# GpSimd takes over the smoothing of the activations of batches 1 to 3 in the first quantised linear of a four-layer decoder kernel

## The chip, the cores and the metric

One core of one Trainium2 chip. The metric is the device time of one execution in microseconds (us), the median of several runs; lower is better. Before the change: 349.69 us, median of 3 runs (348.36 to 349.85).

## The reference

Four residual layers on x (4 batches x 256 tokens x 256): a quantised gated linear pair, a mixture of 8 experts, an attention over a context, and a mixture of 32 experts. The change lies in the first layer, in the first of its two quantised linears (x is the normalised input, 256 x 256 per batch; w is `fside`, 256 x 256 per batch):

```python
def _smooth_quant_linear(x, w):
    amax_x = jnp.max(jnp.abs(x), axis=0)
    amax_w = jnp.max(jnp.abs(w), axis=0)
    s = jnp.sqrt(jnp.maximum(amax_x, EPS) / jnp.maximum(amax_w, EPS))
    s = jnp.maximum(s, EPS)
    xs = x / s
    ws = w * s
    x_scale = jnp.maximum(jnp.max(jnp.abs(xs), axis=-1, keepdims=True), EPS) / QMAX
    w_scale = jnp.maximum(jnp.max(jnp.abs(ws), axis=-1, keepdims=True), EPS) / QMAX
    x_q = jnp.clip(jnp.round(xs / x_scale), -QMAX, QMAX)
    w_q = jnp.clip(jnp.round(ws / w_scale), -QMAX, QMAX)
    return x_q @ w_q.T * x_scale * w_scale.T

def _expert_forward(xe, guw, dw):          # one batch
    h = _smooth_quant_linear(xe, guw)      # the linear of this change
    gate, up = jnp.split(h, 2, axis=-1)
    return _smooth_quant_linear(jax.nn.silu(gate) * up, dw)
...
x = x + jnp.tanh(g_xattn[0]) * _L0_xattn_ref(_layernorm(x, axis=-1), fside_BxS2xS2_0, ctx_1024)
```

## The kernel before

The four batches go through the quantised linear one behind the other; a batch's activations and weights lie as four rows of 256 in each partition (`xw[:, b, 0:2]` activations, `xw[:, b, 2:4]` weights). TensorE spreads 1/s and s over the partitions into a PSUM bank, ScalarE copies the row of s to SBUF (`rowk`) for batches 1 to 3, GpSimd multiplies the weights of these batches by it, and VectorE multiplies the activations by the row of 1/s straight from PSUM (for batch 0 both). VectorE then finds the four maxima of each partition over both products, makes the scales (`row_scales`), and ScalarE scales and rounds the rows. VectorE clips to bfloat16 (`quantise`), TensorE transposes, VectorE clips from PSUM (`keep_turned`), and TensorE multiplies. The order on VectorE is fixed by the list of calls: `scale_batch` 0, 1, 2, `quantise` 0, `scale_batch` 3, `quantise` 1, `keep_turned` 0, `row_scales` 3, and so on. The later layers start when the quantised pair has been added to x.

Of the kernel before, what the change touches and what calls it, by code (L numbers as in the profile page):

```python
# [6 lines left out]
ALU = mybir.AluOpType  # L7
# [7 lines left out]
P = 128  # L15
B, S, D = 4, 256, 256
NT = B * S // P
TPB = S // P
DC = D // P
C = 128  # L20
# [71 lines left out]
def program(nc, x, fside, ctxt, g_x, g_f, rw0, gu0, dn0a, dn0b, wqk, bqk, rw1, ebias, w1, consts, out):  # L92
    with ExitStack() as ctx:
        def sb(name, shape, dt=F32):
            return ctx.enter_context(nc.sbuf_tensor(name, shape, dt))

        def sem(name):
            return ctx.enter_context(nc.semaphore(name))
# [7 lines left out]
        bank = [ctx.enter_context(nc.psum_tensor(f"bank{i}", [P, 512], F32)) for i in range(8)]  # L106
# [14 lines left out]
        ln = sb("ln", [P, NT, D])  # L121
# [108 lines left out]
        early = Taken(LATE * W1, SPACE)  # L230
# [3 lines left out]
        xw = early(B, 4, D)  # L234
# [4 lines left out]
        sg = early(B, TPB, C)  # L239
        aq = early(B, TPB, C)  # L240
        yq = early(2, TPB, D)
        rowk = early(B, D)
        qk = early(B, 2, S)
        ex = early(B, 2, S)
        att = early(B, 2, S)
# [40 lines left out]
        dve_chain = sem("dve_chain")  # L286
# [18 lines left out]
        rowk_kept = sem("rowk_kept")  # L305
# [84 lines left out]
        def after(eng, s, value):  # L390

            if not (isinstance(value, int) and value <= 0):
                eng.wait_ge(s, value)

        def load_table(engine, table, F, first, least, most):

            n = min(AHEAD, F.pairs - first)
            _, values = nc.values_load_multi_w_load_instructions(table[0:1, first:first + n], engines=[engine], min_val=least,
                                                                 max_val=most, skip_runtime_bounds_check_because=CLAMPED)
            return {first + i: v for i, v in enumerate(values)}  # L400
# [53 lines left out]
        @block.gpsimd  # L454
        def _(pool):
            nc.gpsimd.memset(expo[:], -0.5).then_inc(pool_ready, 1)
            pool.wait_ge(pool_ready, 1)

            def root(dst, src, n):
                return nc.gpsimd.tensor_tensor(dst, src, expo[:].to_broadcast([P, n]), ALU.pow)  # L460

            def norm_root(layer, b):
                pool.wait_ge(stats_ready, layer * B + b + 1)
                at = slice(TPB * b, TPB * b + TPB)
                root(rstd0[:, at], var[:, at], TPB).then_inc(rstd_ready, 1)

            def norm_roots(layer):
                for b in range(B):
                    norm_root(layer, b)

            def smooth_root(n, cols):
                pool.wait_ge(ratio_ready, n)
                root(ratio[:, 1, cols], ratio[:, 0, cols], cols.stop - cols.start).then_inc(root_ready, 1)

            def packed_rows(F):

                f = F.f
                pool.wait_ge(tokens_known, f + 1)
                pool.wait_ge(ln_out[f], 16 * B)
                for j in range(F.packed):  # L480

                    after(pool, t_xT_psum[f], j - RING + 1)
                    nc.gpsimd.indirect_dma_start(  # L483
                        xg[:, j % RING, :], None, ln_rows[f],
                        bass.IndirectOffsetOnAxis(ap=token_i[:, j:j + 1], axis=0)).then_inc(in_xg[f][j % RING], 16)
                pool.wait_ge(results_known, f + 1)
                for j in range(F.packed):

                    pool.wait_ge(t_y[f], j + F.n)
                    nc.gpsimd.indirect_dma_start(  # L490
                        results[f], bass.IndirectOffsetOnAxis(ap=result_i[:, j:j + 1], axis=0),
                        xy[:, D * j:D * j + D], None).then_inc(y_out[f], 16)

            norm_roots(0)
            smooth_root(1, slice(0, B * DC))

            def weight_products(rnd, b, width, src):
                pool.wait_ge(rowk_kept, rnd * (B - 1) + b)
                nc.gpsimd.tensor_tensor(xw[:, b, 2:4, 0:width], src, rowk[:, b:b + 1, 0:width].to_broadcast([P, 2, width]),
                                        ALU.mult).then_inc(products_ready, 1)  # L500

            def gated(b):
                pool.wait_ge(qsilu, b + 1)
                nc.gpsimd.tensor_tensor(aq[:, b, :, :], sg[:, b, :, :], hq[:, b, :, C:2 * C], ALU.mult).then_inc(a_ready, 1)

            for b in range(1, B):
                weight_products(0, b, D, fs[:, b, :, :])
            gated(0)
            gated(1)
            gated(2)  # L510
            smooth_root(2, FIRST_HALF)
            gated(3)
            smooth_root(3, SECOND_HALF)
            weight_products(1, 1, C, cx[:, 1, :, :])
            weight_products(1, 2, C, cx[:, 2, :, :])
            weight_products(1, 3, C, cx[:, 3, :, :])

            def add_quantised(b):
                pool.wait_ge(yq_ready, b + 1)
                for t in range(TPB):  # L520
                    n = TPB * b + t
                    nc.gpsimd.tensor_tensor(xr[:, n, :], xr[:, n, :], yq[:, b % 2, t, :], ALU.add).then_inc(x_done, 1)  # L522

            add_quantised(0)
            add_quantised(1)
            add_quantised(2)
            norm_roots(1)
            packed_rows(F0)
            norm_roots(2)
            norm_roots(3)  # L530
            packed_rows(F1)

        @block.scalar
        def _(act):
# [40 lines left out]

            def keep_row(rnd, b, width):
                act.wait_ge(rows_ready, rnd * B + b + 1)
                at = S + C if rnd else D
                nc.scalar.copy(rowk[:, b, 0:width], bank[4 * rnd + b][:, at:at + width]).then_inc(rowk_kept, 1)

            def round_rows(rnd, b, width):
                act.wait_ge(qscale_ready, rnd * B + b + 1)
# [20 lines left out]
            for b in range(1, B):  # L603
                keep_row(0, b, D)
# [13 lines left out]
            gate_silu(3)  # L618
            divide_attention(3)
            keep_row(1, 1, C)  # L620
            round_rows(1, 0, C)
            keep_row(1, 2, C)
# [148 lines left out]
        def _(dve):  # L771
            chain = [0]

            def tick(ins):

                chain[0] += 1
                ins.then_inc(dve_chain, 1)
                return chain[0]

            def link(ins):  # L780

                dve.wait_ge(dve_chain, tick(ins))
# [64 lines left out]
            def col_max(dst, src):  # L847
                return nc.vector.tensor_reduce(dst, src, AX_X, ALU.max, apply_absolute_value=True)  # L848
# [35 lines left out]
            def rows_of_scales(rnd, b, width):  # L884
                at = S if rnd else 0
                return bank[4 * rnd + b][:, at:at + 2 * width].rearrange("p (k w) -> p k w", k=2)

            def scale_acts(rnd, b, width, acts):

                dve.wait_ge(rows_ready, rnd * B + b + 1)  # L890
                if b:
                    dve.wait_ge(rowk_kept, rnd * (B - 1) + b)
                rows = rows_of_scales(rnd, b, width)
                return tick(nc.vector.tensor_tensor(xw[:, b, 0:2, 0:width], acts, rows[:, 0:1, :].to_broadcast([P, 2, width]),  # L894
                                                    ALU.mult))

            def scale_first_weights(rnd, width, weights):
                rows = rows_of_scales(rnd, 0, width)
                return tick(nc.vector.tensor_tensor(xw[:, 0, 2:4, 0:width], weights, rows[:, 1:2, :].to_broadcast([P, 2, width]),
                                                    ALU.mult))  # L900

            def row_scales(rnd, b):

                dve.wait_ge(dve_chain, last_max[rnd, b])
                link(nc.vector.tensor_scalar(qsc[:, b, :], amq[:, b, :], Q_EPS, 1.0 / QMAX, ALU.max, ALU.mult))  # L905
                nc.vector.reciprocal(qrc[:, b, :], qsc[:, b, :]).then_inc(qscale_ready, 1)  # L906

            def find_maxima(rnd, b, width, products):
                if b:
                    dve.wait_ge(products_ready, rnd * (B - 1) + b)  # L910
                dve.wait_ge(dve_chain, products)
                last_max[rnd, b] = tick(col_max(amq[:, b, :], xw[:, b, :, 0:width]))

            def quantise(rnd, b, width):
# [52 lines left out]
                return ln[:, TPB * b:TPB * b + TPB, :]  # L967

            def scale_batch(rnd, b, width, acts, weights=None, scales=True):
                products = scale_acts(rnd, b, width, acts)  # L970
                if b == 0:
                    products = scale_first_weights(rnd, width, weights)
                elif scales:
                    row_scales(rnd, b - 1)
                find_maxima(rnd, b, width, products)
# [857 lines left out]
```

## Time and profile before

| | before |
|---|---|
| time, median of 3 | 349.69 us |
| profiled execution: its time / its span | 349.18 us / 347.3 us |
| busy: PE, DVE, ACT, POOL | 306.0, 229.8, 180.9, 120.5 us |
| share of the chain that ended last: PE, DVE, DMA, ACT, POOL | 72%, 12%, 5%, 3%, 2% |

PE is TensorE, DVE is VectorE, ACT is ScalarE and POOL is GpSimd. The span is the time on the chip from the first instruction to the last in the profiled execution. The chain is followed back from the last instruction, at each step to what released it. The stage of the change lies between 23 and 46 us of the span.

### The profile page before, as it was taken

Reading aid. Unit: us, or ns where it says so; the run is one execution under the profiler, and the core shown is the slowest. Engines: PE = TensorE matmul, PEld = TensorE weight load, DVE = VectorE, ACT = ScalarE, POOL = GpSimd, SP = SyncE. Lnnn points to the kernel's source line nnn. Section 1 sums busy time; section 2 is a strip of 40 time slices with the busy share of each in tenths; the row PEclk is TensorE's granted clock in tenths of the full one; section 3 lists DMA queues with packets and bytes.
Section 4 is the critical chain, followed back from the end, with each engine's and each line's share of the span. In section 5 each row is a group of like instructions: output and inputs, shape, how many; then the busy total and the mean of one; then the engine's idle time right before and its main releaser. Section 6 shows DMA issues by size and latency. Waiting matters only on the chain.

```text
span 347.3 us, 6113 instructions
## 1 busy us (share of the span) xinstructions
PE 306.0 (88%) x1592; PEld 243.6 (70%) x1592; DVE 229.8 (66%) x786; ACT 180.9 (52%) x538; POOL 120.5 (35%) x136
## 2 busy tenths in 40 slices
PE   1994767899989999999989259999999999999996
PEld 1783655598857777788767225588888787878874
DVE  4899988847362333342586486368888878768756
ACT  3768837672236454556166600267667567765310
POOL 1114233600444333443122002656553046665500
PEclk9998756999999999999999756599999999999999
DMA  8793000389322211113994000323222012222297
GB/s 245 241 411 157 0 0 3 96 385 362 96 62 62 60 32 61 62 59 115 414 430 150 30 0 15 93 78 87 80 76 63 0 59 81 93 92 77 92 335 270
DMA packets 15312, 44.51 MB, mean 128 GB/s; under 512 B 3120, under 2 KB 9520, under 8 KB 14640
## 3 DMA queue, kind: packets, MB, share of 16 engines
q1 hardware_dynamic: 9200, 30.67, 23.2%
q0 software_dynamic: 4608, 12.59, 11.4%
q10 hardware_dynamic: 1472, 0.87, 1.0%
q8 instruction: 15, 0.25, 0.3%
q14 instruction: 17, 0.14, 0.2%
HBM read 34.68 MB, written 9.44 MB: 127 GB/s over the span
## 4 chain that ended last, share of the span: by engine, by line
PE 72%; DVE 12%; DMA 5%; issue 3%; ACT 3%; POOL 2%; SPq 1%; DVEq 0%; ACTq 0%; POOLq 0%
PE bank L1369 56%; PE bank L1366 12%; DMA space<-results 3%; PE bank L1698 2%; DMA space<-in_ctxt 2%; PE bank L1614 2%; PE bank L1685 1%; POOL xr L522 1%; DVE space L894 1%; DVE amq L848 1%; SPq L436 1%; DVE space L932 1%; DMA results<-space,result_i 1%; ACT ln L553 1%; DVE qsc L905 1%
## 5 line engine op out<-in xcount | busy, mean ns | idle before, releaser
L1369 PE MATMUL bank<-space 128*128 (+4 forms) x650 | 160.0, 387 | 2.7 <-DVE space L925 1.4
L1369 PEld LDWEIGHTS bank<-space 128*128 128x128 f32 (+1 forms) x650 | 110.5, 186 | 27.4 <-issue 3.8
L483 POOL DMA_INDIRECT space<-ln_rows,token_i x48 | 45.7, 952 | 83.6 <-PE bank L1366 34.2
L1224 DVE SCALAR_TENSOR_TENSOR space<-space,keep,bank 128x256 f32 x86 | 41.3, 480 | 40.0 <-PE bank L1369 24.2
L1366 PE MATMUL bank<-cst,space 128*128 128x128 f32 (+1 forms) x285 | 54.4, 287 | 12.9 <-DMA space<-in_ctxt 7.3
L490 POOL DMA_INDIRECT results<-space,result_i x48 | 46.7, 973 | 54.7 <-DVE space L1224 54.4
L1366 PEld LDWEIGHTS bank<-cst,space 128*128 128x128 f32 (+1 forms) x285 | 38.6, 148 | 25.5 <-issue 11.8
L695 ACT ACTIVATE space<-space 128x128 f32<-128x128 f32 x71 | 22.1, 311 | 41.8 <-DVE space L1244 41.8
L1244 DVE TENSOR_SCALAR space<-bank 128x256 f32<-128x256 f32 x71 | 30.2, 426 | 15.4 <-PE bank L1369 12.8
L653 ACT COPY space<-space 128x256 f32 x86 | 35.5, 413 | 1.3 <-ACT space L647 0.8
L701 ACT COPY space<-bank 128x128 f32<-128x128 f32 (+1 forms) x86 | 24.7, 288 | 18.6 <-PE bank L1366 18.0
L647 ACT COPY space<-bank 128x256 f32<-128x256 f32 x48 | 18.1, 376 | 24.1 <-PE bank L1366 24.0
L1369 PE MATMUL bank<-space,lnT 128*128 128x256 f32 (+1 forms) x128 | 29.9, 366 | 0.0
L1236 DVE SCALAR_TENSOR_TENSOR space<-space,own 128x128 f32<-128x128 f32 x63 | 22.1, 350 | 4.1 <-issue 2.2
L553 ACT ACTIVATE ln<-xr,nmr,rstd 128x256 f32<-128x256 f32 x32 | 17.3, 593 | 14.0 <-DVE nmr L843 14.0
L1369 PEld LDWEIGHTS bank<-space,lnT 128*128 128x128 f32 x128 | 22.1, 190 | 2.8
L460 POOL TENSOR_TENSOR rstd<-var,expo 128x2 f32<-128x2 f32 x16 | 11.4, 710 | 34.3 <-DVE var L840 34.3
L1369 PE MATMUL bank<-zero 128*128 128x512 bf16 x45 | 16.1, 489 | 0.8 <-ACT attT L631 0.8
L584 ACT ACTIVATE space<-space,magic,qrc 128x256 f32<-128x256 f32 (+1 forms) x32 | 14.8, 536 | 2.0 <-DVE qrc L906 1.9
L695 ACT ACTIVATE space<-bank 128x176 f32<-128x176 f32 (+1 forms) x31 | 9.3, 301 | 8.1 <-PE bank L1369 7.5
L823 DVE BATCH_NORM_STATS2 stats<-xr 128x6 f32<-128x256 f32 x32 | 12.0, 416 | 1.8 <-DMA xr<-in_x 1.6
L1236 DVE SCALAR_TENSOR_TENSOR space<-space,own,bank 128x176 f32<-128x176 f32 x23 | 9.1, 395 | 4.4 <-ACT space L695 2.0
(199 smaller groups left out, 389.5 us busy)
## 6 DMA issues: line engine op xcount, KB each, us to landing
space<-in_w SPq DMA_DIRECT2D x1, 6528.0 KB, 19.8
space<-in_w SPq DMA_DIRECT2D x1, 6144.0 KB, 19.2
space<-results SPq DMA_DIRECT2D x8, 512.0 KB, 7.6
space<-in_gu SPq DMA_DIRECT2D x1, 3520.0 KB, 11.6
ln_rows<-ln SPq DMA_DIRECT2D x8, 256.0 KB, 10.6
space<-results SPq DMA_DIRECT2D x8, 256.0 KB, 5.1
space<-in_dn0a SPq DMA_DIRECT2D x1, 1408.0 KB, 15.5
xr<-in_x SPq DMA_DIRECT2D x4, 256.0 KB, 6.2
```

The costliest lines, as they stand in the source:

```text
L483: nc.gpsimd.indirect_dma_start(xg[:, j % RING, :], None, ln_rows[f], bass.IndirectOffsetOnAxis(ap=token_i[:, j:j + 1], axis=0)).then_inc(i ...
L490: nc.gpsimd.indirect_dma_start(results[f], bass.IndirectOffsetOnAxis(ap=result_i[:, j:j + 1], axis=0), xy[:, D * j:D * j + D], None).then_ ...
L553: nc.scalar.activation(ln[:, t, :], xr[:, t, :], ACT.Identity, bias=nmr[:, t:t + 1], scale=rstd[:, t:t + 1]).then_inc(normed, 1)
L647: nc.scalar.copy(xy[:, D * (i + 1):D * (i + 2)], bank[i % 2][:, 0:D]).then_inc(t_xT_kept[F.f], 1)
L653: nc.scalar.copy(xT[:, s % 2, :, :].rearrange("p c s -> p (c s)"), xy[:, bass.ds(tiles[s] + D, D)]).then_inc(t_xT[f], 1)
L695: nc.scalar.activation(sil[:, s % 2, 0:hidden], src, ACT.Silu).then_inc(t_silu[f], 1)
L701: nc.scalar.copy(hT[:, s % 2, 0:F.h_chunks, :], bank[2 + s % 2][:, 0:P * F.h_chunks].rearrange("p (c s) -> p c s", c=F.h_chunks)).then_inc ...
L1224: nc.vector.scalar_tensor_tensor(out_tile, out_tile, keep[:, s:s + 1], bank[6 + s % 2][:, 0:D], ALU.mult, ALU.add).then_inc(t_y[f], 1)
L1236: nc.vector.scalar_tensor_tensor(hid[:, s % 2, 0:hidden], sil[:, s % 2, 0:hidden], own[:, s:s + 1], up, ALU.mult, ALU.mult).then_inc(t_h[f ...
L1244: nc.vector.tensor_scalar(clip[:, s % 2, :], bank[4 + s % 2][:, 0:2 * F.hidden], ALPHA, -ALPHA, ALU.min, ALU.max).then_inc(t_clip[f], 1)
L1366: return nc.tensor.transpose(dst, src, idn)
L1369: return nc.tensor.matmul(dst, lhsT, rhs, start=start, stop=stop)
```

## The change

For batches 1 to 3 of the first linear, ScalarE copies both rows (1/s and s, 512 columns) to SBUF, GpSimd multiplies first the activations and then the weights of a batch, and VectorE's multiplication of the activations is gone. VectorE makes the scales of the batch before and then waits for GpSimd's second product before it looks for the maxima. Batch 0 and the second linear are as before.

```diff
-        rowk = early(B, D)
+        rowk = early(B, 2, D)
...
             def weight_products(rnd, b, width, src):
                 pool.wait_ge(rowk_kept, rnd * (B - 1) + b)
-                nc.gpsimd.tensor_tensor(xw[:, b, 2:4, 0:width], src, rowk[:, b:b + 1, 0:width].to_broadcast([P, 2, width]),
+                nc.gpsimd.tensor_tensor(xw[:, b, 2:4, 0:width], src, rowk[:, b, 1:2, 0:width].to_broadcast([P, 2, width]),
                                         ALU.mult).then_inc(products_ready, 1)
+
+            def act_products(b):
+                pool.wait_ge(rowk_kept, b)
+                nc.gpsimd.tensor_tensor(xw[:, b, 0:2, :], ln[:, TPB * b:TPB * b + TPB, :],
+                                        rowk[:, b, 0:1, :].to_broadcast([P, 2, D]), ALU.mult)
...
             for b in range(1, B):
+                act_products(b)
                 weight_products(0, b, D, fs[:, b, :, :])
...
             def keep_row(rnd, b, width):
                 act.wait_ge(rows_ready, rnd * B + b + 1)
-                at = S + C if rnd else D
-                nc.scalar.copy(rowk[:, b, 0:width], bank[4 * rnd + b][:, at:at + width]).then_inc(rowk_kept, 1)
+                if rnd:
+                    nc.scalar.copy(rowk[:, b, 1, 0:width], bank[4 + b][:, S + C:S + 2 * C]).then_inc(rowk_kept, 1)
+                else:
+                    nc.scalar.copy(rowk[:, b, :, :], bank[b][:].rearrange("p (k w) -> p k w", k=2)).then_inc(rowk_kept, 1)
...
             def find_maxima(rnd, b, width, products):
                 if b:
                     dve.wait_ge(products_ready, rnd * (B - 1) + b)
-                dve.wait_ge(dve_chain, products)
+                after(dve, dve_chain, products)
...
             def scale_batch(rnd, b, width, acts, weights=None, scales=True):
+                if b and not rnd:
+                    row_scales(0, b - 1)
+                    find_maxima(0, b, width, 0)
+                    return
                 products = scale_acts(rnd, b, width, acts)
```

## Rows read from the trace of the kernel before

**Rows 1.** Timeline of the stage: start us, duration us, engine, line, operation, out<-in, count

```profile
25.60 0.38 ACT L579 COPY space<-bank 128x256 f32<-128x256 f32 x1
...
26.05 3.72 POOL L499 TENSOR_TENSOR space<-space 128x512 f32<-128x512 f32 x3 [4.20 <-ACT space L579]
...
26.90 0.68 DVE L894 TENSOR_TENSOR space<-ln,bank 128x512 f32<-128x512 f32 x1
...
27.50 1.07 DVE L905 TENSOR_SCALAR qsc<-amq 128x4 f32<-128x4 f32 x1
...
31.83 0.68 DVE L918 TENSOR_SCALAR space<-space 128x1024 bf16<-128x1024 f32 x1
...
33.32 1.20 DVE L848 TENSOR_REDUCE amq<-space 128x4 f32<-128x1024 f32 x1
```

**Rows 2.** Line 905 alone: duration ns min/median/max, first and last start us, forms

```profile
L905 DVE TENSOR_SCALAR qsc<-amq x8: 157/170/1073, 27.5 to 56.7; 128x4 f32<-128x4 f32 x8
```

**Rows 3.** Line 631 alone, a copy of 512 columns by ScalarE

```profile
L631 ACT COPY attT<-bank x4: 587/600/619, 61.6 to 63.1; 128x512 f32<-128x512 f32 x4
```

## The prediction

> Between 23 and 46 us VectorE is the engine that sets the pace, and the chain of waits runs through its scales, maxima and clips; later stages start from its results, so a shift here should reach the end nearly whole.
>
> The change takes three products of 0.68 us from VectorE, 2.0 us in all [rows 1]. It gives GpSimd three more of 3.72 / 3 = 1.24 us each. Its first can start when ScalarE has copied 512 columns, about 0.60 us instead of 0.38 [rows 1, 3], so at about 26.3 us; six products then end one behind the other at 28.75 (weights of batch 1), 31.2 (batch 2) and 33.75 (batch 3). VectorE's maxima wait for these. Before, the maxima of batch 3 began at 33.32 us [rows 1], so even with nothing else they begin 0.4 us later.
>
> A second cost comes with it. A scale that takes 0.17 us as a rule took 1.07 us while GpSimd was multiplying [rows 1, 2]: it ended as GpSimd's second product did, at about 28.5 us. I read this as VectorE's operations from SBUF to SBUF waiting for the end of GpSimd's current product. GpSimd now multiplies without a break until 33.75. The scales of batch 1, due at 30.1, end at 31.3; the maxima of batch 2 end at 32.7; the first clip (0.68 us, at 31.83 before [rows 1]) then waits until 33.75 and ends at 34.4; the scales of batch 2 end at 34.8, and the maxima of batch 3 begin there. That is 34.8 - 33.3 = 1.5 us later than before; everything behind it keeps its order. Were the clip not to wait, it would be about 0.7 us.
>
> The strongest way in which it ends clearly slower: the longer pause of TensorE keeps its granted clock, already 0.56 between 30.7 and 37.1 us, low for some of the work behind it as well, which would bring 352.5 us.
>
> I forecast no change by the half-per-cent bound, on its slow side: 351.2 us, range 349.8 to 352.8; faster 0.05, within 0.5% 0.52, slower 0.43.

## The result, and the profile after

The kernel takes 351.29 us (median of 20 runs, 349.01 to 353.40) beside 349.34 us before (median of 20, 348.10 to 350.94). The ratio is 1.0052, with a 95% interval of 1.0033 to 1.0072: 1.2 to 2.5 us slower. The profiled execution of after took 349.59 us with a span of 347.7 us, near the fast end of its runs, so the cost is read from the stage and not from the span.

| | before | after |
|---|---|---|
| time, median of 20 | 349.34 us | 351.29 us |
| profiled execution: time / span | 349.18 / 347.3 us | 349.59 / 347.7 us |
| busy: PE, DVE, ACT, POOL | 306.0, 229.8, 180.9, 120.5 us | 304.3, 229.8, 182.1, 124.4 us |

VectorE has three products of 0.68 us less and is still busy for 229.8 us: an instruction that stands blocked is shown as busy, as the lengthened scales and clip in the lines below show.

The stage starts at a slightly different time in every execution. I therefore count from the start of the reciprocal that ends the smoothing scales, which the change does not touch. In the kernel before it stands at 22.99 us in the timeline (columns: start us, duration us, engine, line, operation, out<-in, count):

```profile
22.99 0.20 DVE L880 RECIPROCAL srs<-srs 128x8 f32<-128x8 f32 x1
```

The same timeline of the kernel after, for the stage. Line 587 is the copy to SBUF, 504 and 499 GpSimd's activation and weight products, 913 the scales, 856 the maxima, 926 the clip, 914 the reciprocal of the scales. Line 504 takes the place of VectorE's line 894 in [rows 1]; the others answer to lines 579, 499, 905, 848 and 918 there.

```profile
22.48 0.20 DVE L888 RECIPROCAL srs<-srs 128x8 f32<-128x8 f32 x1
...
25.09 1.22 ACT L587 COPY space<-bank 128x512 f32<-128x512 f32 x2
...
25.76 1.27 POOL L504 TENSOR_TENSOR space<-ln,space 128x512 f32<-128x512 f32 x1 [4.41 <-ACT space L587]
26.50 0.55 DVE L913 TENSOR_SCALAR qsc<-amq 128x4 f32<-128x4 f32 x1
...
26.99 1.26 POOL L499 TENSOR_TENSOR space<-space 128x512 f32<-128x512 f32 x1
...
28.21 1.27 POOL L504 TENSOR_TENSOR space<-ln,space 128x512 f32<-128x512 f32 x1
28.29 1.22 DVE L856 TENSOR_REDUCE amq<-space 128x4 f32<-128x1024 f32 x1 [1.02 <-POOL space L499]
...
29.44 1.27 POOL L499 TENSOR_TENSOR space<-space 128x512 f32<-128x512 f32 x1
29.54 1.19 DVE L913 TENSOR_SCALAR qsc<-amq 128x4 f32<-128x4 f32 x1
30.66 1.27 POOL L504 TENSOR_TENSOR space<-ln,space 128x512 f32<-128x512 f32 x1
30.77 0.18 DVE L914 RECIPROCAL qrc<-qsc 128x4 f32<-128x4 f32 x1
30.86 1.19 DVE L856 TENSOR_REDUCE amq<-space 128x4 f32<-128x1024 f32 x1
...
31.89 1.27 POOL L499 TENSOR_TENSOR space<-space 128x512 f32<-128x512 f32 x1
31.97 1.74 DVE L926 TENSOR_SCALAR space<-space 128x1024 bf16<-128x1024 f32 x1
...
33.63 0.16 DVE L913 TENSOR_SCALAR qsc<-amq 128x4 f32<-128x4 f32 x1
...
33.91 1.19 DVE L856 TENSOR_REDUCE amq<-space 128x4 f32<-128x1024 f32 x1
```

Three things are to be seen. VectorE waits 1.02 us for the weight product of batch 1. The scales of batch 1, 0.16 us when nothing blocks them, last 1.19 us and end at 30.73, as a product of GpSimd does (29.44 + 1.27 = 30.71). The clip, 0.68 us before [rows 1], lasts 1.74 us and ends 0.55 us after GpSimd's last product (31.89 + 1.27 = 33.16). Not all of VectorE's operations from SBUF to SBUF are held up: maxima that run while GpSimd multiplies last the 1.2 us that they always last, and the reciprocal of the scales at 30.77 lasts its 0.18 us.

So the maxima of batch 3 begin 33.91 - 22.48 = 11.43 us after the reciprocal, where they began 33.32 - 22.99 = 10.33 us after it [rows 1]: 1.10 us later. What came and went on VectorE up to there: three products less, about 0.60 us each in the sequence (-1.8); the wait for a product (+1.02); blocked instructions 0.38 + 1.02 + 1.06 = 2.46 us instead of the 0.90 us in [rows 1, 2] (+1.56). That makes +0.8 us; the remaining 0.3 us are small gaps, such as the scales, which now wait for the end of the maxima just ahead of them (26.50 = 25.25 + 1.25, 29.54 = 28.29 + 1.25), where a product used to start 1.1 us after the start of the maxima.

### The profile page after: what moved, and what is told of

The parts are those of the page before. It is cut to its first block, busy times and chain, and to the rows that moved or that the text cites. A ratio compares the mean times of both kernels' runs of the same rounds, so it can differ in the third digit from the quotient of the medians.

```text
span 347.7 us, 6107 instructions
## 1 busy us (share of the span) xinstructions
PE 304.3 (88%) x1592; PEld 242.3 (70%) x1592; DVE 229.8 (66%) x783; ACT 182.1 (52%) x538; POOL 124.4 (36%) x139
## 4 chain that ended last, share of the span: by engine, by line
PE 72%; DVE 12%; DMA 6%; ACT 4%; issue 2%; POOL 1%; SPq 1%; DVEq 0%; ACTq 0%; POOLq 0%
PE bank L1381 56%; PE bank L1378 12%; DMA space<-results 3%; PE bank L1710 2%; DMA space<-in_ctxt 2%; PE bank L1626 2%; DVE amq L856 1%; PE bank L1697 1%; ACT space L592 1%; SPq L436 1%; DVE space L933 1%; DVE space L940 1%; DVE space L926 1%; DMA results<-space,result_i 1%; ACT space L579 1%
## 5 line engine op out<-in xcount | busy, mean ns | idle before, releaser
L1381 PE MATMUL bank<-space 128*128 (+4 forms) x650 | 158.2, 384 | 2.4 <-DVE space L933 1.2
L1381 PEld LDWEIGHTS bank<-space 128*128 128x128 f32 (+1 forms) x650 | 109.2, 184 | 27.1 <-issue 3.5
L1378 PEld LDWEIGHTS bank<-cst,space 128*128 128x128 f32 (+1 forms) x285 | 39.3, 149 | 25.5 <-issue 11.4
L1381 PE MATMUL bank<-space,lnT 128*128 128x256 f32 (+1 forms) x128 | 30.7, 374 | 0.0
L1381 PEld LDWEIGHTS bank<-space,lnT 128*128 128x128 f32 x128 | 22.8, 196 | 3.0
L1378 PE MATMUL bank<-identb,space 128*128 128x128 bf16 x48 | 5.3, 266 | 8.0 <-DVE space L926 7.9
```

Of the source, the lines that this page charges most:

```text
L1378: return nc.tensor.transpose(dst, src, idn)
L1381: return nc.tensor.matmul(dst, lhsT, rhs, start=start, stop=stop)
```

## The experiments

All four kernels are counted in the same way, each in one profiled execution:

| kernel | maxima of batch 3 begin, us after the reciprocal | first normalisation of the next layer | ratio to before, 95% interval |
|---|---|---|---|
| before | 10.33 | 41.87 | 1 |
| after | 11.43 | 42.78 | 1.0052 (1.0033 to 1.0072) |
| before + 3 unused GpSimd products | 11.82 | 43.94 | 1.0031 (1.0006 to 1.0056) |
| after, activation products left out | 9.14 | 40.52 | 0.9949 (0.9927 to 0.9971) |
| after, TensorE's pause filled | 11.44 | 42.96 | 1.0065 (1.0035 to 1.0095) |
| before, TensorE's pause filled | 10.34 | 41.56 | 0.9987 (0.9965 to 1.0009) |

The first normalisation is counted from the reciprocal too. These lines show, first for before and then for after, GpSimd's first addition to x (lines 522 and 528) and ScalarE's first normalisation of the next layer (lines 553 and 559):

```profile
58.90 4.36 POOL L522 TENSOR_TENSOR xr<-xr,space 128x256 f32<-128x256 f32 x6 [4.85 <-DVE space L945]
...
64.86 1.09 ACT L553 ACTIVATE ln<-xr,nmr,rstd 128x256 f32<-128x256 f32 x2 [1.19 <-DVE nmr L843]
```

```profile
58.73 4.36 POOL L528 TENSOR_TENSOR xr<-xr,space 128x256 f32<-128x256 f32 x6 [4.86 <-DVE space L953]
...
65.26 1.09 ACT L559 ACTIVATE ln<-xr,nmr,rstd 128x256 f32<-128x256 f32 x2
```

### Extra products on GpSimd that nobody waits for

The theory was that VectorE's scales and clip, which go from SBUF to SBUF, wait while GpSimd multiplies; the rival, that the products are merely ready late. Here no product that VectorE needs comes later.

```diff
+        spare = early(2, D)
...
             for b in range(1, B):
                 weight_products(0, b, D, fs[:, b, :, :])
+            for b in range(1, B):
+                nc.gpsimd.tensor_tensor([spare, yq[:, 0, :, :], yq[:, 1, :, :]][b - 1], fs[:, b, :, :], rowk[:, b:b + 1, :].to_broadcast([P, 2, D]), ALU.mult)
```

> The kernel before, with three more products of 512 columns on GpSimd behind the weight products; nobody reads them, and the products that VectorE waits for come no later. If the shift comes from VectorE's SBUF operations waiting while GpSimd multiplies, the scales of batch 1 end at 31.1 us instead of 30.6, the first clip waits until about 33.5 and the maxima of batch 3 begin near 35.1 instead of 33.3: 1.8 us later, and the kernel takes 350.7 to 351.3 us. If the shift comes only from products that are ready late, nothing moves: the maxima of batch 3 at 33.3 and the time of the kernel before within 0.4 us.

The timeline of this kernel (500: weight products, 510: the unused ones, 897: VectorE's products of the activations, 908: scales, 921: clip, 851: maxima):

```profile
22.40 0.20 DVE L883 RECIPROCAL srs<-srs 128x8 f32<-128x8 f32 x1
...
25.47 3.72 POOL L500 TENSOR_TENSOR space<-space 128x512 f32<-128x512 f32 x3 [4.19 <-ACT space L582]
...
29.14 3.72 POOL L510 TENSOR_TENSOR space<-space 128x512 f32<-128x512 f32 x3
29.24 0.68 DVE L897 TENSOR_TENSOR space<-ln,bank 128x512 f32<-128x512 f32 x1
29.84 0.60 DVE L908 TENSOR_SCALAR qsc<-amq 128x4 f32<-128x4 f32 x1
...
31.69 1.72 DVE L921 TENSOR_SCALAR space<-space 128x1024 bf16<-128x1024 f32 x1
...
34.22 1.20 DVE L851 TENSOR_REDUCE amq<-space 128x4 f32<-128x1024 f32 x1
```

The clip is blocked for 1.04 us and the scales of batch 1 for 0.44 us by products that nobody reads; the maxima of batch 3 begin 1.49 us later than before (1.8 expected), and the kernel is 0.31% slower, 1.1 us of 349.43. Its median, 350.31 us, lies a little under the 350.7 to 351.3 us expected. VectorE's product at 29.24, which reads one operand from PSUM, keeps its 0.68 us beside GpSimd. So occupying GpSimd delays VectorE with no late data at all. As lateness alone foresaw no shift, it is not needed for a slowdown.

### GpSimd's activation products left out

The activation rows of batches 1 to 3 are filled with ones early and are not smoothed in this kernel; the rest is the kernel after.

```diff
             norm_roots(0)
+            nc.gpsimd.memset(xw[:, 1:B, 0:2, :], 1.0)
             smooth_root(1, slice(0, B * DC))
...
             for b in range(1, B):
-                act_products(b)
                 weight_products(0, b, D, fs[:, b, :, :])
```

> The kernel after, without GpSimd's three activation products: the activation rows of batches 1 to 3 are filled once with ones, early, and are not smoothed, so VectorE has its 2.0 us less and GpSimd has its three weight products only. If the three extra products on GpSimd are the cause (by waiting for the SBUF port or by lateness), the first clip takes its usual 0.68 us, the maxima of batch 3 begin about 0.8 us earlier than before, and the kernel takes 348.5 to 349.2 us. If the cause is something else in the change (ScalarE's copies of 512 columns, the new order of scales and maxima), it stays at 350.5 us or more.

The timeline of this kernel (line numbers as in the kernel after, but GpSimd's weight products are line 500):

```profile
23.34 0.20 DVE L888 RECIPROCAL srs<-srs 128x8 f32<-128x8 f32 x1
...
25.95 1.22 ACT L587 COPY space<-bank 128x512 f32<-128x512 f32 x2
...
26.62 3.71 POOL L500 TENSOR_TENSOR space<-space 128x512 f32<-128x512 f32 x3 [4.48 <-ACT space L587]
...
29.26 1.10 DVE L913 TENSOR_SCALAR qsc<-amq 128x4 f32<-128x4 f32 x1
...
31.59 0.68 DVE L926 TENSOR_SCALAR space<-space 128x1024 bf16<-128x1024 f32 x1
...
32.48 1.19 DVE L856 TENSOR_REDUCE amq<-space 128x4 f32<-128x1024 f32 x1
```

The clip is back at 0.68 us, and the maxima of batch 3 begin 1.19 us earlier than before, though ScalarE still copies 512 columns and VectorE has the new order. The kernel is 0.51% faster than before (about 1.8 us). Both are more than expected: 0.8 us earlier, and 348.5 to 349.2 us, where the median was 348.11 us. Its later layers work on other values, since the activations are not smoothed, so the count in the stage is firmer than the time of the whole kernel. So taking the products from VectorE alone is a gain, and GpSimd's three products alone turn it into a loss: 11.43 - 9.14 = 2.29 us.

### TensorE's pause filled, in both kernels

TensorE idles for 5.73 us before the first transposes in after, and for 3.03 us in before (the number in brackets is the idle time ahead of the line; first before, then after):

```profile
32.57 1.04 PE L1366 MATMUL bank<-identb,space 128*128 128x128 bf16 x8 [3.03 <-DVE space L918]
```

```profile
33.76 1.04 PE L1378 MATMUL bank<-identb,space 128*128 128x128 bf16 x8 [5.73 <-DVE space L926]
```

The rival was that a longer pause lowers its granted clock and that this is what costs. In both kernels matmuls of zeros that nobody reads were put into the pause, 38 in after and 20 in before:

```diff
             weight_scales(0, 0)
+            pe.wait_ge(expd, 2 * B)
+            for _ in range(38):
+                mm(bank[7][:, S:2 * S], zero[:].bitcast(BF16)[:, 0:P], zero[:].bitcast(BF16)[:, 0:S])
             turn_quantised(0, 0, D, DC)
```

> The kernel after, with 38 matmuls of zeros that nobody reads behind the scales of batch 0, while TensorE otherwise idles for 5.7 us. If part of the change's cost is that TensorE's longer pause lowers its granted clock, the clock stays at 1.00 through 34 to 38 us and the kernel gains 0.5 us or more on the kernel after, and comes nearer to the kernel before with its own pause filled. If the cost lies in VectorE's path alone, the two filled kernels stand 1.0 to 2.0 us apart, as the unfilled ones do.

> The kernel before, with 20 such matmuls of zeros at the same place, where TensorE otherwise idles for 3.0 us: the partner of the kernel after with its pause filled. If the clock is the cause of the difference, the two filled kernels come within 0.5 us of each other; if VectorE's path is, this one is 1.0 to 2.0 us faster.

Busy time by stretch; the third column from the end is the granted clock of TensorE (1.00 is 2.4 GHz, 0.50 is 1.2 GHz). The kernel before with its pause filled:

```profile
30.00:34.00 4.00, 2.14 (x22) 1.60 (x19) 3.97 (x8) 3.72 (x9) 0.00 (x0) 1.00 0.01 2
34.00:38.00 4.00, 3.12 (x32) 2.58 (x32) 3.90 (x10) 3.72 (x10) 0.20 (x1) 1.00 0.00 0
38.00:42.00 4.00, 2.27 (x20) 1.54 (x20) 3.86 (x10) 3.13 (x9) 1.83 (x3) 1.00 0.00 0
```

The kernel after with its pause filled:

```profile
30.00:34.00 4.00, 3.02 (x28) 2.46 (x26) 3.93 (x5) 3.60 (x8) 4.00 (x4) 1.00 0.01 2
34.00:38.00 4.00, 2.51 (x23) 2.20 (x24) 3.93 (x10) 3.00 (x8) 0.01 (x1) 0.79 0.00 0
38.00:42.00 4.00, 3.35 (x31) 3.00 (x29) 3.71 (x10) 3.08 (x9) 1.02 (x2) 0.79 0.00 0
```

The unfilled kernel before, for comparison:

```profile
30.00:34.00 4.00, 1.43 (x11) 1.43 (x12) 3.93 (x9) 3.72 (x9) 0.00 (x0) 0.69 0.02 6
34.00:38.00 4.00, 3.39 (x22) 2.85 (x22) 3.96 (x10) 3.72 (x9) 0.00 (x0) 0.50 0.00 0
```

The kernel after with its pause filled, in finer stretches:

```profile
34.00:36.00 2.00, 1.12 (x12) 0.93 (x12) 1.97 (x5) 1.27 (x4) 0.01 (x1) 1.00 0.00 0
36.00:38.00 2.00, 1.39 (x11) 1.26 (x12) 1.97 (x6) 1.74 (x5) 0.00 (x0) 0.57 0.00 0
38.00:40.00 2.00, 2.00 (x17) 1.85 (x16) 1.94 (x6) 2.00 (x6) 0.07 (x1) 0.58 0.00 0
40.00:42.00 2.00, 1.35 (x17) 1.14 (x14) 1.78 (x5) 1.08 (x4) 0.96 (x2) 1.00 0.00 0
```

In before the clock stayed at 1.00 from 30 to 42 us. In after it was not held as expected: it was 1.00 to 36 us, 0.57 and 0.58 from 36 to 40 us, and 1.00 again from 40 us. The medians are 348.76 and 350.96 us, 2.2 us apart (1.0 to 2.0 us expected if the cost lies in VectorE's path), no nearer than the unfilled kernels' 1.95 us. The maxima of batch 3 stand 11.44 and 10.34 us after the reciprocal, 1.10 us apart as without the filling; they begin at 34.76 us in after and 32.61 us in before, while the clock was at 1.00 in both. So the clock does not cause this shift. What it does to the work behind, this pair does not settle, as the clock fell in one of the two.

## Why the prediction was near in time, and where its sum was off

Forecast were 351.2 us, no change by the bound of half a per cent, on its slow side; measured were 351.29 us and a ratio of 1.0052, whose interval (1.0033 to 1.0072) lies on both sides of that bound but clear of 1. It is a small, real slowdown. Part of the nearness is luck: the forecast added 1.5 us to 349.69 us, the median of 3 runs of the old kernel; on the 349.34 us of its 20 runs it would have been 350.8 us.

**The main cause is that the three products moved to GpSimd cost VectorE more in waiting than they had cost it in work.** With these three products left out, and everything else as in the changed kernel, the maxima of batch 3 began 9.14 us after the smoothing scales were done; with them 11.43; in the old kernel 10.33. Relief of VectorE alone brings 1.19 us, the products on GpSimd take 2.29 us back. In time the kernel without them was 0.51% faster than the old one, the changed one 0.52% slower.

Point by point:

- *GpSimd's six products run one behind the other at 1.24 us each and the last ends at 33.75 us.* They ran from 25.76 to 33.16 us, 1.23 us each. Right: the reciprocal that ends the smoothing scales began at 22.99 us in the trace of the old kernel and at 22.48 us in that of the changed one, and counted from it the last product ended after 33.16 - 22.48 = 10.68 us, where 33.75 - 22.99 = 10.76 us were forecast. The Trainium skill, page "GPSIMD Engine Reference", section "4.1 Engine selection", puts such an elementwise operation with two inputs at about twice VectorE's time; the trace agrees, 1.27 us beside 0.68 us for VectorE's product with one operand in PSUM.
- *Scales and clip of VectorE, which go from SBUF to SBUF, wait for the end of GpSimd's current product.* Right for these: a scale of 0.16 us lasted 1.19 us and the clip of 0.68 us lasted 1.74 us. Put for VectorE's operations from SBUF to SBUF at large, as the forecast had it, it is too wide: the reciprocals of the scales, which also go from SBUF to SBUF, kept 0.18 us beside GpSimd. They were blocked in the same way when the old kernel got three more GpSimd products that nobody read (clip 1.72 us), with the maxima 1.49 us later and the kernel 0.31% slower. The Trainium skill, page "SBUF — State Buffer", section "Who interferes with whom", describes one pair of ports that the two engines share as an exclusive lock for a whole instruction, which such operations on one tensor with scalars can take and the search for a maximum does not; the trace agrees, since the scales and the clip were held up and the maxima kept their 1.2 us beside GpSimd.
- *The maxima of batch 3 begin 1.5 us later.* The mechanism was right, the sum too large: it was 1.10 us. I let 0.4 us pass between the end of the clip and these maxima, for the scales of batch 2; it was 0.20 us (33.71 to 33.91), because the scales overlap the end of the clip. The clip itself also ended 0.2 us earlier, counted from the reciprocal (33.71 - 22.48 = 11.23 instead of 34.4 - 22.99 = 11.41).
- *A shift there reaches the end nearly whole.* This step was not borne out. On the way the shift changed: 1.10 us at the maxima of batch 3, 0.34 us at GpSimd's first addition to x (58.73 - 22.48 = 36.25 instead of 58.90 - 22.99 = 35.91), 0.91 us at the first normalisation of the next layer. When the old kernel got three unused GpSimd products, 1.49 us became 2.07 us at that normalisation, and with TensorE's pause filled in both kernels 1.10 us became 1.40 us. TensorE's granted clock differed between the two kernels there: from 54 to 58 us it was 0.50 before and 0.89 to 0.97 after, from 60 to 64 us it was 1.00 before and 0.50 after. This may be what makes the shift shrink and grow; no run isolates it. The measured times differ by more than the stage, 1.2 to 2.5 us. So the time came closer to the forecast than its sum deserved: the stage explains 1.1 us, and where the remainder, up to 1.4 us, arises stays open.
- *The strongest way to be clearly slower: a longer pause of TensorE keeps its clock low.* It did not show in this stage. The pause grew from 3.03 to 5.73 us before the first transposes, yet the clock was back at 1.00 at about 38 us in both kernels (38 to 39 us: 0.85 before, 1.00 after). With unused matmuls in the pause the kernels were still 2.2 us apart (350.96 and 348.76 us), and the maxima of batch 3, which began with the clock at 1.00 in both, still 1.10 us. Behind them the clock of the changed kernel fell to 0.57 all the same, so a part of the clock in the remainder is not excluded.

How much of the 1.10 us is lateness (products that are ready late) and how much blocking was not separated by a run. An estimate from the trace of the changed kernel: GpSimd's last product ends 33.16 - 22.48 = 10.68 us after the reciprocal, so with no blocking at all the maxima could have begun about 0.35 us later than before; the other 0.75 us would be blocking.

## What to carry to other kernels

Moving work from VectorE to GpSimd is not free parallelism: here VectorE gave away 2.0 us of work, GpSimd took 1.23 us where VectorE had taken 0.68, and the short scales and the clip behind it were blocked for 2.46 us, where it had been 0.90 us before. Before such a move, look at which VectorE instructions fall into the time when GpSimd would be busy: maxima, short reciprocals, and products with one operand in PSUM, kept their time, while the scales and the clip (operations on one tensor with scalars, from SBUF to SBUF) did not. VectorE's busy share does not show the damage, since blocked instructions count as busy (229.8 us before and after); compare the duration of one shape of instruction in and out of GpSimd's stretch.

## What the runs showed of the hardware that was not expected

Before the changed stage is reached, executions already differ by 1.1 us: the reciprocal that ends the smoothing scales started between 22.27 and 23.34 us in the six traces, the two ends being the old kernel with filled pause and the changed one without the activation products. A single span is therefore a poor measure of a change of this size.

Holding TensorE's clock up in this stage brought the old kernel nothing clear of noise: the granted clock went from 0.50 to 1.00 between 34 and 38 us once the pause was filled, and the time ratio was 0.9987, with an interval of 0.9965 to 1.0009. The clock fell to 0.50 later in the same trace, between 44 and 56 us, after TensorE had been busy for 0.44 of the 2.00 us from 42 to 44 us.
